# Grouped cross attention: the exponentials of four of the eight steps move behind that step's evictions on ScalarE

### What is the reference?

```
# hidden_states (8, 256, 512), encoder_hidden_states (8, 256, 512); 16 heads of 128, 4 key/value heads
q = rms_norm((hidden_states @ Wq).reshape(B, S, 16, 128), q_norm_w)
k = rms_norm((encoder_hidden_states @ Wk).reshape(B, S_enc, 4, 128), k_norm_w)
v = (encoder_hidden_states @ Wv).reshape(B, S_enc, 4, 128)
k, v = repeat(k, 4, axis=2), repeat(v, 4, axis=2)
scores = einsum('bqhd,bkhd->bhqk', q, k) * 128 ** -0.5
probs = softmax(scores, axis=-1)
out = einsum('bhqk,bkhd->bqhd', probs, v).reshape(B, S, 2048) @ Wo
x = layernorm(x + out)
```

### What does the change do?

Only ScalarE's order changes. In steps 0, 1, 4 and 5 the exponentials stay at the head of the step, in the place of S. In steps 2, 3, 6 and 7 they come last, behind the evictions of that step's early items, T, late items and O. No instruction is added or removed; the orders of TensorE, VectorE and GpSimd are as they were.

```diff
+        EARLY_EXPS = (0, 1, 4, 5)
+
...
                 for n, step in enumerate(grouped_schedule(prev, own, following)):
+                    left = own
                     for what, whose, h in step:
                         of = u if whose == "own" else 1 - u
                         of_w = {"prev": w - 1, "own": w, "next": w + 1}[whose]
                         if what == "S":
-                            exps(h)
+                            if n in EARLY_EXPS:
+                                exps(n)
+                                left = False
                         elif what == "T":
...
+                    if left:
+                        exps(n)
                     for k in placed(SPLITS_AT, w, n):
                         round_piece(k)
```

### Where does the old version spend its time?

How to read it: one execution, slowest core, us unless ns; L and a number is a source line. 1 busy time by engine, 2 the same in 40 slices (tenths; PEclk the granted TensorE clock), 3 DMA queues, 4 the chain that set the end, 5 groups by cost and what they waited for, 6 DMA issues and landing times. The chain is left out here.

```text
span 4000.7 us, 48773 instructions
## 1 busy us (share of the span) xinstructions
PE 3229.5 (81%) x16434; PEld 2107.9 (53%) x16467; DVE 1840.8 (46%) x3379; ACT 1259.5 (31%) x3220; POOL 455.2 (11%) x469
## 2 busy tenths in 40 slices
PE   6999568877875799999688857888788888699894
PEld 5666322222221578678455536777677777444442
DVE  5666556666664221121266645554555555211113
ACT  2333234444443011111244334444444443111110
POOL 1000100000001100000000013222233221400002
PEclk9999778898987899999899979999888989899997
DMA  1000254444342100000100021011110100610223
GB/s 64 21 21 16 66 80 69 68 68 68 68 72 72 53 22 11 11 22 6 40 22 21 21 64 53 28 42 45 61 48 27 37 32 17 249 58 32 98 80 123
DMA packets 128285, 207.67 MB, mean 52 GB/s; under 512 B 9720, under 2 KB 60376, under 8 KB 128128
## 3 DMA queue, kind: packets, MB, share of 16 engines
q1 hardware_dynamic: 111424, 166.86, 16.2%
q0 software_dynamic: 7664, 27.40, 2.0%
q10 hardware_dynamic: 9040, 11.33, 0.9%
HBM read 146.87 MB, written 58.29 MB: 51 GB/s over the span
## 5 line engine op out<-in xcount | busy, mean ns | idle before, releaser
L1148 DVE TENSOR_REDUCE x_minus_max<-banks 128x2 f32<-128x1024 f32 x256 | 309.1, 1222 | 175.8 <-PE banks L1256 173.0
L1093 ACT ACTIVATE x_probs<-banks 128x512 f32<-128x512 f32 x512 | 290.9, 596 | 289.2 <-PE banks L1274 216.6
L1274 PE MATMUL banks<-x_stacked_q,x_stacked_k 105*128 105x512 bf16 x512 | 210.2, 422 | 78.5 <-ACT x_probs L1093 57.6
L481 ACT ACTIVATE a_probs<-banks,a_minus_max 128x128 f32<-128x128 f32 (+1 forms) x512 | 209.0, 425 | 146.8 <-DVE a_minus_max L564 144.9
L1256 PE MATMUL banks<-x_stacked_k,x_stacked_q 102*128 102x512 bf16 x512 | 174.4, 427 | 88.3 <-DMA x_stacked_k<-x_mask_parts_dram 63.6
L2070 ACT ACTIVATE x_probs<-banks,x_minus_max,x_rroot 128x256 f32<-128x256 f32 x256 | 142.3, 560 | 274.7 <-DVE x_minus_max L2173 274.7
L2007 POOL TENSOR_TENSOR x_probs<-x_probs,x_inverse 128x512 f32<-128x512 f32 x128 | 141.9, 1109 | 663.0 <-DVE x_inverse L2272 663.0
L1274 PEld LDWEIGHTS banks<-x_stacked_q,x_stacked_k 105*128 105x128 bf16 x512 | 50.8, 100 | 297.7 <-ACT x_probs L1093 187.1
L105 PE MATMUL banks<-x_w_o_high,x_ctxT_high 128*128 128x512 f32 x256 | 127.4, 498 | 68.4 <-DVE x_kT_rest L2259 60.6
L2724 DVE TENSOR_TENSOR m_h<-banks,m_silu 128x512 f32<-128x512 f32 x39 | 27.0, 691 | 319.1 <-PE banks L2840 165.5
L564 DVE TENSOR_REDUCE a_minus_max<-banks 128x2 f32<-128x512 f32 (+1 forms) x192 | 131.7, 686 | 83.8 <-remote 57.3
(11 more groups left out here) (377 smaller groups left out, 7892.0 us busy)
## 6 DMA issues: line engine op xcount, KB each, us to landing
x_x<-x_after SPq DMA_DIRECT2D x24, 512.0 KB, 4.1
x_parts_dram<-x_parts SPq DMA_DIRECT2D x16, 768.0 KB, 8.7
x_stacked_q<-x_parts_dram SPq DMA_DIRECT2D x48, 256.0 KB
x_stacked_k<-x_parts_dram SPq DMA_DIRECT2D x48, 256.0 KB
x_after<-a_z SPq DMA_DIRECT2D x16, 512.0 KB, 2.8
x_after<-x_z SPq DMA_DIRECT2D x16, 512.0 KB, 2.9
x_context<-in_ctxT SPq DMA_DIRECT2D x16, 512.0 KB, 5.0
m_w<-in_m_g SPq DMA_DIRECT2D x8, 1024.0 KB, 5.5
```

The costliest lines, as they stand in the source:

```text
L481: ins = act.activation(probs[:, n % 3, i * width:(i + 1) * width], psum[uses.bank(use)][:, i * width:(i + 1) * width], ACT.Exp, bias=minus ...
L1093: act.activation(probs[:, n % 8, :], psum[at.bank(f"exp{n}")], ACT.Exp, scale=SCALE)\
L1148: dve.tensor_reduce(minus_max[:, c % 2, h % 4, 2 * (n % 2):2 * (n % 2) + 2], at.pair(use), AX.X, ALU.max, negate=True)\
L1274: ins = pe.matmul(psum[at.bank(use)], stacked[1][u][:, h, s * P:(s + 1) * P], stacked[0][u][:, h, :], start=True, stop=True)
```

### What were the times without the change?

| | before |
|---|---|
| time, median of 3 runs | 3999.43 us (3989.26 to 4010.76) |
| profiled execution, its own time | 4002.97 us |
| span of the profiled execution | 4000.7 us |
| TensorE (PE) matmul busy | 3229.5 us, 81% of the span |
| VectorE (DVE) busy | 1840.8 us, 46% |
| ScalarE (ACT) busy | 1259.5 us, 31% |
| exponentials, L2070 ACT | x256, mean 560 ns, engine idle before them 274.7 us, ended by the bias from DVE L2173 |
| mean granted TensorE clock | 0.913 of full speed |
| window 2462 to 3378 us, in the stage | PE busy 754.58 us of 916, DVE 479.52, ACT 377.42, granted clock 0.90 |

### What did the forecast say?

TensorE was taken to bound the stage, stopped by three waits a period. Shorter waits (83 us) plus a faster clock (65 us) made about 150 us less: 3850 us, range 3790 to 3920 us.

### Did it help?

Faster: a run takes 3.7% less time than it did.

The changed kernel took 3855.26 us (median of 4 runs, 3849.09 to 3859.18), the kernel before 4002.39 us (4 runs). The ratio is 0.9634, 95% interval 0.9604 to 0.9664: 147 us less.

A forecast was written before the change was run, and what follows sets the result against it.

The forecast's parts named there:

- The three waits: TensorE's waits for kT's rest (step 6), xT0 (step 2), xT1 (step 3): 1.6, 1.6 and 0.9 us less a period.
- The smaller gain of step 3: Step 3, wait for xT1: only 0.9 us, since step 2's reciprocal now waits for late exponentials.
- The wait for v's rest: Step 7's transposes come sooner, which should remove most of a roughly 1.1 us wait a step later.
- the sum of 83 us: Waits shortened across the stage: 5.2 us a period, 83 us over 16 periods.
- The clock: TensorE's half-clock work behind the three gaps: 5 to 7 us a period estimated, 4 us counted, 65 us in all.
- the remaining gaps: TensorE's gaps left after the change, 1.4 to 2.4 us: not all will keep the clock, so 4 us counted.
- The delay of the exponentials: Results needed three steps later by T, S's bank two steps later: delay mostly hidden, tightest at next step 0's S.
- The fear on the other side: Late exponentials hold reciprocal, maxima and S's bank; each of 64 costs 1.2 us, nothing gained: 4075 us; slower, chance 0.02.

### Why was the prediction nearly right, and where it was off?

**The main cause.** In this stage TensorE stood idle three times a period (in steps 2, 3 and 6) for a bank that VectorE frees, and VectorE was waiting for ScalarE, which waited for the bias and took two exponentials (about 1.2 us) before it evicted a transpose that was long finished. Putting the exponentials behind those evictions shortens TensorE's idle time in the stage from 176.1 to 95.0 us. The shorter gaps keep TensorE's clock up, 0.98 instead of 0.90 on the mean of the stage, and the same matmuls take 738.2 us instead of 801.3. Together that is 144.2 of the 146.9 us between the profiled executions. That it is the eviction of these transposes was shown by a run in which only they were moved ahead of the exponentials, while the other evictions of the step stayed behind the exponentials: 3856.24 us, the same as the changed kernel's 3855.26.

**The time.** 3850 us was predicted, with 3790 to 3920; 3855.26 was measured. That the sum came so close is partly luck: one of its terms was off by 10.9 us, and others made up for it.

**The three waits.** Predicted was 1.6 us less in steps 2 and 6 and 0.9 in step 3, from the length of VectorE's idle time. Measured, as the total before and after over about 15 times each: in step 6, for the bank of kT (a transpose of the keys), 60.6 to 34.7 us, 1.7 each; in step 2, for the bank of xT0 (a transpose of the input), 51.5 to 23.9, 1.8 each; in step 3, for xT1, 40.5 to 24.0, 1.0 each. The smaller gain of step 3 has the reason that was forecast: VectorE's reciprocal of step 2 now waits for the late exponentials, 0.68 us in 13 of the 16 periods. In the run with the exponentials behind the early transposes but ahead of everything else the reciprocal did not wait, and step 3's wait fell to 13.3 us.

**The wait for v's rest: this term was mis-sized.** This is a fourth wait, in step 1, for the bank that VectorE frees when it has written the rest of v. The prediction took one wait of 1.1 us seen in one period and counted 1.1 us for each of the 16, 17.6 us. The kernel before waits for v's rest only 6 times, 6.7 us in all, and none of the six lies before 2990 us, so none in the first half of the heads. In the second half VectorE also normalises the output rows at the end of step 7 (1.71 us at 3019.86), just ahead of the next step's maxima, and only there was v's rest late enough for TensorE to feel it; that the normalising is the reason was not tried by itself. With the exponentials late in step 7 alone those 6.7 us vanished, and the kernel took 3985.26 us, 17 less than before. The 10.9 us too many were made up by the three waits (70.0 us against 66 forecast) and by smaller waits (4.5 us), so the sum of 83 us met 81.1 by luck: errors that cancel.

**The clock.** Predicted was 4 us a period, 65 us; TensorE's busy time fell by 63.0, 3.9 a period. That this is a cause of its own, and not a by-product of the order, was shown with the old order kept and part of the gaps filled with idle work: the clock rose from 0.90 to 0.98 and the kernel took 3931.81 us, 70 us less than before. The Trainium skill, "TensorE: Matmul & The Clock Gate", Part 1, puts it as a default state that is throttled and that activity releases; the trace agrees, transposes of a constant gave 66.8 us of stage back.

The prediction's reason for counting only 4 us was that the remaining gaps, which it put at 1.4 to 2.4 us (its own figures give 1.7 to 2.4), would not all keep the clock. That held. Over the 4 us behind a gap the clock was 1.00 after all 26 gaps of 1.23 to 1.67 us in steps 2 and 3. Behind the 14 gaps of 2.05 to 3.55 us in step 6 it fell six times, to 0.57 to 0.67 on the mean of those 4 us. Windows of the kernel after, two steps 6 with gaps of the same length and what follows each (length, then busy time and instructions of PE, PEld, DVE, ACT, POOL, the granted clock, DMA share, GB/s):

```profile
3025.44:3027.78 2.34, 0.00 (x1) 0.00 (x1) 2.31 (x6) 0.80 (x2) 1.87 (x2) 1.00 0.00 0
3027.78:3031.78 4.00, 4.00 (x22) 3.45 (x23) 1.85 (x4) 0.19 (x1) 0.00 (x0) 1.00 0.00 0
3077.73:3080.07 2.34, 0.00 (x1) 0.01 (x1) 2.31 (x6) 0.80 (x2) 1.87 (x2) 1.00 0.00 0
3080.07:3084.07 4.00, 4.00 (x11) 3.22 (x12) 1.14 (x2) 0.00 (x0) 0.00 (x0) 0.60 0.00 0
```

In two stretches of 52 us, 2401 to 2453 at the start of the stage and 2765 to 2817 where the halves of the heads change, the clock is still 0.90. Longer waits stand there: it was 0.50 behind waits of 3.96 and 2.30 us in the first, and of 3.09, 3.34 and 4.30 us in the second.

**The delay of the exponentials.** The fear on the other side was that each of the 64 late pairs costs its 1.2 us on TensorE's path (4075 us). In the time it costs nothing that can be seen: VectorE's reciprocal waits for them 25.9 us in the whole stage, the run with the exponentials behind the early transposes alone took that away (0.4 us) and was no faster (3856.24 us), and with the exponentials late in all eight steps the kernel still took 3861.71 us. Their results are wanted steps later, as forecast, and TensorE shows no wait for a bank of S.

### What carries over to other kernels?

Where engines walk one list in order, look for an instruction that waits for a late result and stands ahead of one whose input has long been there; if the follower frees something that the bottleneck engine waits for, swap them, and leave the other places alone, since the swap gains only there (steps 2, 3 and 6 here, and 17 us in step 7; late in all eight steps the kernel took 3861.71 us and not less). Price a gap of TensorE as its length plus the half-clock stretch that can follow it: here 63 us of 144 came from the clock. Count over the whole stage how often the clock falls, since gaps of equal length did not all cost it. And before a wait seen once is multiplied by the number of periods, count how often the list of waits has it.

### What did the runs show of the hardware that was not expected?

**Waits of 2.1 to 2.7 us also cost clock, but not each time.** In the kernel before, a gap of 2.72 us (3046.24 to 3048.96) at a granted clock of 1.00 was followed by 4.54 us of work at 0.63 on average; the 0.50 began only 1.5 us after the work had resumed, at about 3050.5. Windows of the kernel before:

```profile
3046.24:3048.96 2.72, 0.00 (x1) 0.03 (x1) 0.74 (x3) 2.65 (x7) 0.02 (x1) 1.00 0.01 3
3048.96:3053.50 4.54, 4.54 (x26) 4.54 (x27) 1.28 (x2) 0.01 (x1) 0.00 (x0) 0.63 0.69 230
```

So it went behind all 13 gaps of 2.54 to 2.73 us in step 3 of the kernel before. In the kernel after the clock fell behind gaps of 2.13, 2.25, 2.33 and 2.34 us in step 6 and stayed at 1.00 behind others of 2.13, 2.24, 2.34 and even 2.86 us, so the length of a gap did not settle it by itself. The clock therefore has to be read in the stretch behind a gap, not in the gap alone.

**VectorE's bias ends when GpSimd's scaling ends.** The bias is a 128x2 operation. It takes 0.16 us where GpSimd is done (at 3022.30 in the kernel before). It took 0.94 us in a step 6 of the kernel after, from 2920.63 to 2921.57, where GpSimd's scaling of the probabilities ran from 2920.51 to 2921.55. With the exponentials late in all steps it ran from 2927.23 to 2927.74 beside a scaling that ended at 2927.73. This is the rule in the stage and not the exception: of the 128 biases of the kernel before, 116 started while a scaling ran, took 0.28 to 0.96 us and ended 0.01 to 0.03 us behind it, and the 12 others took 0.16 us. In the kernel after it was 114, ending 0.01 to 0.04 us behind the scaling, and 14 at 0.16. VectorE's maxima, which read PSUM, took their 0.67 us beside the scaling too (at 2926.53). The Trainium skill, "SBUF — State Buffer", "SBUF: two separate sides", calls the port pair that VectorE and GpSimd share "an exclusive lock, not a bandwidth split", which a VectorE operation with two SBUF inputs meets against a GpSimd operation that reads SBUF. The bias has two such inputs, and these rows agree; no run here moved the scaling alone, so the lock as the cause is argued, not shown. In step 6 the bias stands in what is left of TensorE's wait: 0.94 us where 0.16 are possible, in a gap of 2.24.
